# Strassen's seven products for half of the third gate-and-up pass of a macaron block on eight cores

## The diff under test

Pass 2 takes tiles 0 to 11 as before and tiles 12 to 23 as six quads, by the same seven products as pass 3. Their weight sums are made during the twelve ordinary tiles, from tiles that are loaded for that alone, two ring slots a quad; the sums for the remaining three quads of pass 3 are made during W1 of block 3, again from tiles loaded for them. The three activation sums that come first go into free buffers, and the last two overwrite their operands. The quads need room for their partial results, so two more tiles of x (10 and 11) are spilled to DRAM and read back, and `b2r` is read again. Wo's evictions of block 3 wait for the last product of gate and up. The stores of the first half of the output move from W1 to W2 of block 3, and the 48 weight conversions that GpSimd issues early on are spread otherwise. Waits and indices that follow from this are left out here.

```diff
-N_GS = 32
+N_GS = {2: 21, 3: 32}
 GS_W = 9 * 14 * 512
+FIRST_QUAD = {2: 6, 3: 3}
+LAST_QUAD = 12
+HALF0 = {2: 0, 3: 12}
+SUM_ORDER = (6, 7, 8, 9, 10, 11, 3, 4, 5)
...
-X_SUMS = (("B21-B11", "B21", "B11", "subtract"), ("B12-B22", "B12", "B22", "subtract"),
+X_SUMS = (("B12-B22", "B12", "B22", "subtract"), ("B21-B11", "B21", "B11", "subtract"),
           ("B11+B22", "B11", "B22", "add"), ("B11+B12", "B11", "B12", "add"),
           ("B21+B22", "B21", "B22", "add"))
+X_NAMES = [x[0] for x in X_SUMS]
...
-                   "B21-B11": (att, 0), "B12-B22": (att, 2048), "B11+B22": (big, 12288),
-                   "B11+B12": (big, 14336), "B21+B22": (b2r_bf, 0)}
-
...
+        att_f, Sf_bf = att.bitcast(F32), Sf.bitcast(BF16)
+        x_parts = {2: {"B11": (fmX, 0), "B21": (fmX, 2048), "B12": (fmZ, 0), "B22": (fmZ, 2048),
+                       "B12-B22": (b2r_bf, 0), "B21-B11": (Sf_bf, 0), "B11+B22": (lntm, 0),
+                       "B11+B12": (fmZ, 0), "B21+B22": (fmX, 2048)},
+                   3: {"B11": (fmY, 0), "B21": (fmY, 2048), "B12": (fmZ, 0), "B22": (fmZ, 2048),
+                       "B21-B11": (att, 0), "B12-B22": (att, 2048), "B11+B22": (big, 12288),
+                       "B11+B12": (big, 14336), "B21+B22": (b2r_bf, 0)}}
+
...
-        def c_buf3(hh):
-            if hh % 2:
-                return x_tm, 6144, 16384
-            return (x_tm, 4096, 16384) if hh % 4 == 0 else (fmX_f, 0, 2048)
+        def t_buf(ps, hh):
+            return x_tm, (12288 if ps == 2 else 0) + (hh % 2) * 2048, 16384
+
+        def c_buf3(ps, hh):
+            lh = hh - HALF0[ps]
+            if ps == 2:
+                return ((att_f, 0, 2048), (big_f, 6144, 8192), (x_tm, 10240, 16384),
+                        (big_f, 6144, 8192))[lh % 4]
+            return ((x_tm, 4096, 16384), (x_tm, 6144, 16384), (fmX_f, 0, 2048),
+                    (x_tm, 6144, 16384))[lh % 4]
 
...
-        def staged_sum(q, u):
+        def staged_sum(z, u):
+            if z >= 6:
+                return att[:, u * 1024:(u + 1) * 1024] if u < 4 else th_bf[:, 0:1024]
             if u == 4:
-                return lntm[:, (q % 2) * 1024:(q % 2 + 1) * 1024]
-            if q % 2:
+                return (lntm, aotm)[z % 2][:, 0:1024]
+            if z % 2:
                 return big[:, 12288 + u * 1024:12288 + (u + 1) * 1024]
             return att[:, u * 1024:(u + 1) * 1024]
...
+            def for_sums(z):
+                for m in range(2):
+                    sum_slot[(z, m)] = len(rows)
+                    rows.append((gu_b[2 * SUM_ORDER[z] + m], s_gs, 5 * (z + 1)))
+
+            def gates(ps):
+                marks[f"gs{ps}"] = len(rows)
+                p0, n = 7 * HALF0[ps], 7 * len(halves(ps))
+                o = (FIRST_QUAD[ps] - 3) * 14 * 512
+                for i in range(N_GS[ps]):
+                    rows.append((gs[:, o + i * SLOT:min(o + (i + 1) * SLOT, GS_W)], s_p,
+                                 p0 + min(4 * i + 4, n)))
...
+                    if b == 3 and i in (3, 7, 11):
+                        for_sums(6 + i // 4)
...
-            gu(2, 0, N_GU), wo(3), sdown(2), w1(3), w2(3)
+            marks["gu2_0"] = len(rows)
+            for i in range(STD2):
+                rows.append((gu_b[i], s_up, pair_no(2, 1, i) + 1))
+                if i % 2:
+                    for_sums(i // 2)
+            gates(2)
+            wo(3), sdown(2), w1(3), w2(3)
...
-            marks["gs"] = len(rows)
-            for i in range(N_GS):
-                rows.append((gs[:, i * SLOT:min((i + 1) * SLOT, GS_W)], s_p,
-                             min(4 * i + 4, 14 * (Q1 - Q0))))
+            gates(3)
...
+        sum_of = {n: z for (z, m), n in sum_slot.items()}
+        store_turn = {sum_slot[(0, 0)] + 7: 0}
+        for z in range(1, 6):
+            store_turn[sum_slot[(z, 0)] + 6] = z
+        for z in range(6, 9):
+            store_turn[sum_slot[(z, 0)] + (7, 7, 7)[z - 6]] = z
...
 
                 e.wait_ge(slots[n - RING][1], slots[n - RING][2])
-                q = (n - RING - marks["gu2_0"]) // 2
-                if Q0 <= q < Q1:
-                    e.wait_ge(s_gs, 5 * (q - Q0 + 1))
-                    e.wait_ge(s_gst[q % 2], stored(q))
+                if n - RING in sum_of:
+                    wait_stored(e, sum_of[n - RING])
+                if marks["gs2"] <= n < marks["gs2"] + N_GS[2]:
+                    wait_stored(e, (4 * (n - marks["gs2"]) + 3) // 14)
+                if n == marks["gs3"]:
+                    wait_stored(e, 7)
+                    wait_stored(e, 8)
...
                 load_slot(n)
-                if (n - marks["gu2_0"]) % 2 == 0 and Q0 <= (n - marks["gu2_0"] - 6) // 2 < Q1:
-                    q = (n - marks["gu2_0"] - 6) // 2
+                if n in store_turn:
+                    z = store_turn[n]
                     for r, (kind, (m, k), _, _, _) in enumerate(QUAD):
                         if kind == "sum":
                             u = QUAD_SUMS.index(r)
-                            e.wait_ge(s_gs, 5 * (q - Q0) + u + 1)
-                            src = staged_sum(q, u).rearrange("p (a c) -> p a c", a=2)
+                            e.wait_ge(s_gs, 5 * z + u + 1)
+                            src = staged_sum(z, u).rearrange("p (a c) -> p a c", a=2)
                         else:
-                            g = marks["gu2_0"] + 2 * q + m
+                            g = sum_slot[(z, m)]
                             e.wait_ge(s_ld[g % RING], 16 * ((g - SL_P2) // RING + 1))
                             src = bass.AP(ring, (g % RING) * SLOT + k * 512,
                                           [[RING * SLOT, 128], [1024, 2], [1, 512]])
-                        e.dma_start(gs_part(q, r), src).then_inc(s_gst[q % 2], 16)
+                        e.dma_start(gs_part(SUM_ORDER[z], r), src).then_inc(s_gst[z % 2], 16)
...
@@ -1092,6 +1144,18 @@
                     for t in range(4):
                         e.dma_start(x_sp[512 + t * 128:512 + (t + 1) * 128, :],
                                     xt(12 + t)).then_inc(s_sp3, 16)
+                if n == marks["gu2_0"] + 3:
+                    e.wait_ge(s_w2x, 24)
+                    e.wait_ge(s_xr0, 64)
+                    for t in range(2):
+                        e.dma_start(x_sp[t * 128:(t + 1) * 128, :], xt(10 + t)).then_inc(s_sp2, 16)
+                if n == marks["d2"] + 8:
+                    e.wait_ge(s_p, 84)
+                    e.dma_start(b2r[:, :], b2r_in).then_inc(s_b2r, 16)
+                    e.wait_ge(s_hq, 12)
+                    e.wait_ge(s_sp2, 32)
+                    for t in range(2):
+                        e.dma_start(xt(10 + t), x_sp[t * 128:(t + 1) * 128, :]).then_inc(s_xr2, 16)
                 if n == marks["d2"] + 20:
 
...
                                     x_sp[512 + t * 128:512 + (t + 1) * 128, :]).then_inc(s_xr3, 16)
-                if n == marks["w13"] + 12:
+                if marks["w23"] + 2 <= n < marks["w23"] + 10:
+                    t = n - marks["w23"] - 2
                     e.wait_ge(s_dx, 112)
-                    for t in range(8):
-                        e.dma_start(out[t * 128:(t + 1) * 128, :], xt(t)).then_inc(s_out, 16)
+                    e.dma_start(out[t * 128:(t + 1) * 128, :], xt(t)).then_inc(s_out, 16)
 
 
             for hf, half, pr, u in ((0, 1, 1, 0), (1, 0, 3, 0), (1, 1, 5, 0), (0, 0, 6, 0)):
...
@@ -1198,12 +1262,41 @@
             for j in range(4):
                 pool_ln_rstd(e, LN2, 0, j)
                 cast_piece(e)
+                if j < 2:
+                    cast_piece(e)
+            for i in range(3):
+                e.wait_ge(s_qk, 5 * i + 1)
                 cast_piece(e)
-            for i in range(4):
-                e.wait_ge(s_qk, 4 * i + 1)
-                cast_piece(e)
+            def quads(ps):
+                if ps == 3:
+                    e.wait_ge(s_out, 128)
+                else:
+                    wait_stored(e, 4)
+                    wait_stored(e, 5)
+                    e.wait_ge(s_sp2, 32)
+                for hh in halves(ps):
+                    t, c = t_buf(ps, hh), c_buf3(ps, hh)
+                    e.wait_ge(s_tc, 4 * hh + 4)
+                    n_free = 2 * ((hh - HALF0[ps]) // 2 - (hh + 1) % 2)
+                    if n_free > 0:
+                        e.wait_ge(s_hq, HALF0[ps] + n_free)
+                    e.tensor_tensor(one(c, 1, 2).rearrange("p (a c) -> p a c", a=2),
+                                    two(t, 0, 2), two(t, 1, 2), op=ALU.add).then_inc(s_cc, 1)
+                    if hh % 2:
+                        q = FIRST_QUAD[ps] + (hh - HALF0[ps]) // 2
+                        e.wait_ge(s_si, hh // 2 + 1)
+                        e.wait_ge(s_te, 4 * hh + 4)
+                        e.wait_ge(s_cc, hh + 1)
+                        for j in range(2):
+                            h, o = h_tile(ps, blocks_of(ps)[j], 2 * q)
+                            e.tensor_tensor(h[:, o:o + 1024], one(c, 2 * j, 2),
```

(171 more changed lines are left out.)

67 lines of the change are left out of this document (7 added, 60 removed).

## What the kernel has to compute

```python
x = batch                                           # (8, 2048, 1024): one (2048, 1024) a core
x = x + 0.5 * ffn(layernorm(x), w_gate, w_up, w_down)
x = x + attn(layernorm(x), Wq, Wk, Wv, Wo, omega, W1, b1, W2, b2, gamma, beta)
x = x + 0.5 * ffn(layernorm(x), w_gate, w_up, w_down)

def ffn(x, w_gate, w_up, w_down):                   # w_gate, w_up (3072, 1024), w_down (1024, 3072), int32
    gate = x @ (w_gate / 127).T
    up   = x @ (w_up / 127).T
    return (silu(gate) * up) @ (w_down / 127).T
```

## The kernel as it stood

| | value |
|---|---|
| time, median of 3 runs | 1741.98 us |
| the profiled execution's own time | 1738.01 us |
| its span on the slowest core | 1736.0 us |
| spans of the eight cores | 1728.5 to 1736.0 us |
| granted TensorE clock, by core | 0.998 to 1.000 |
| PE busy | 1715.2 us (99%) |
| DVE busy | 898.3 us (52%) |
| ACT busy | 482.5 us (28%) |
| POOL busy | 285.5 us (16%) |
| PE's share of the chain that ended last | 94% |
| DMA's share of that chain | 3% |
| bytes moved | 319.87 MB, mean 184 GB/s |

### One profiled run, no edit

How to read it: one execution, slowest core, us unless ns; L and a number is a source line. 1 busy time by engine, 2 the same in 40 slices (tenths; PEclk the granted TensorE clock), 3 DMA queues, 4 the chain that set the end, 5 groups by cost and what they waited for, 6 DMA issues and landing times.

```text
span 1736.0 us, 30156 instructions; the slowest of 8 cores (1728.5 to 1736.0 us)
## 1 busy us (share of the span) xinstructions
PE 1715.2 (99%) x9136; PEld 820.8 (47%) x9136; DVE 898.3 (52%) x1811; ACT 482.5 (28%) x1032; POOL 285.5 (16%) x397
## 2 busy tenths in 40 slices
PE   8999999989999999999999999999999999999999
PEld 5444444445554445544455445544444444444444
DVE  4132434247679455754476457834434830366765
ACT  3112101324431126422642155311110132035500
POOL 3011201001111011201020112100000020049910
PEclk9999999999999999999999999999999999999999
DMA  8999998998779976897689679875673696455445
GB/s 180 227 224 207 199 220 218 162 199 146 152 134 202 257 182 158 186 201 176 157 180 189 169 170 192 183 194 180 214 212 116 172 278 217 137 167 156 149 133 176
DMA packets 206346, 319.87 MB, mean 184 GB/s; under 512 B 121968, under 2 KB 138224, under 8 KB 206192
## 3 DMA queue, kind: packets, MB, share of 16 engines
q1 hardware_dynamic: 193376, 271.73, 58.3%
q0 software_dynamic: 12816, 46.21, 18.6%
HBM read 282.03 MB, written 77.86 MB: 207 GB/s over the span
## 4 chain that ended last, share of the span: by engine, by line
PE 94%; DMA 3%; DVE 1%; issue 1%; ACT 0%; SPq 0%; DVEq 0%; POOL 0%; ACTq 0%; POOLq 0%
PE d_ps L1265 30%; PE d_ps L1298 18%; PE d_ps L1321 17%; PE d_ps L1398 12%; PE d_ps L1502 5%; PE d_ps L1365 3%; PE a_ps L1365 3%; DMA ring<-gu_b 2%; DMA att<-att 1%; PE a_ps L703 1%; PE a_ps L801 1%; PE a_ps L704 1%; PE a_ps L755 1%; DMA ring<-gu_i 0%; PE a_ps L827 0%
## 5 line engine op out<-in xcount | busy, mean ns | idle before, releaser
L1265 PE MATMUL d_ps<-fmX,ring 128*128 128x512 bf16 x1136 | 259.2, 379 | 0.0
L1321 PE MATMUL d_ps<-ring,big 128*128 128x512 bf16 x1024 | 235.9, 379 | 0.1
L724 ACT ACTIVATE att<-a_ps,nmax 128x128 bf16<-128x128 f32 x512 | 146.5, 369 | 227.0 <-DVE nmax L711 200.0
L1265 PE MATMUL d_ps<-fmZ,ring 128*128 128x512 bf16 x864 | 200.3, 383 | 3.2 <-DMA ring<-gu_b 3.2
L1298 PE MATMUL d_ps<-fmZ,ring 128*128 128x512 bf16 x768 | 180.1, 379 | 0.1
L1265 PEld LDWEIGHTS d_ps<-fmX,ring 128*128 128x128 bf16 x1136 | 109.6, 98 | 126.4
L1570 ACT ACTIVATE th_t<-d_ps 128x512 f32<-128x512 f32 x107 | 63.9, 597 | 342.3 <-PE d_ps L1265 339.5
L1321 PEld LDWEIGHTS d_ps<-ring,big 128*128 128x128 bf16 x1024 | 95.0, 98 | 99.4 <-issue 0.4
L1298 PE MATMUL d_ps<-fmX,ring 128*128 128x512 bf16 x640 | 140.3, 379 | 0.0
L1265 PEld LDWEIGHTS d_ps<-fmZ,ring 128*128 128x128 bf16 x864 | 83.5, 99 | 100.6 <-issue 7.5
L1782 DVE SCALAR_TENSOR_TENSOR x_tm<-d_ps,x_tm 128x512 f32<-128x512 f32 x144 | 93.2, 684 | 48.5 <-PE d_ps L1398 48.5
(11 more groups left out here) (184 smaller groups left out, 2230.6 us busy)
## 6 DMA issues: line engine op xcount, KB each, us to landing
ring<-w_b SPq DMA_DIRECT2D x128, 512.0 KB, 4.6
ring<-d_c SPq DMA_DIRECT2D x63, 512.0 KB, 4.9
ring<-gu_b SPq DMA_DIRECT2D x58, 512.0 KB, 5.2
w_b<-w_f POOLq DMA_DIRECT2D x32, 512.0 KB, 8.7
ring<-gs SPq DMA_DIRECT2D x31, 512.0 KB, 3.7
ring<-gu_i POOLq DMA_DIRECT2D x24, 512.0 KB, 12.4
gu_b<-ring SPq DMA_DIRECT2D x24, 512.0 KB, 25.7
ring<-q_b SPq DMA_DIRECT2D x16, 512.0 KB, 5.6
```

The source lines that it names most:

```text
L724: r = e.activation(ftm[:, o + j * 128:o + (j + 1) * 128], p_of(t)[:, j * 128:(j + 1) * 128], AF.Exp, bias=nmax[:, (t % 2) * 4 + j:(t % 2) ...
L1265: r = e.matmul(d_ps[bank][:, :], ring[:, so + g * 1024 + k * 128:so + g * 1024 + (k + 1) * 128], xT[:, k * 512:(k + 1) * 512], start=(k == ...
L1321: r = e.matmul(d_ps[t][:, :], lhs[:, o:o + 128], ring[:, so + i * 512:so + (i + 1) * 512], start=(s == 0 and i == 0), stop=(s == n_slots - ...
```

## On the chip

The kernel now needs 0.78% more time.

The changed kernel is slower. Its time is 1.0078 times that of the kernel before, with a 95% interval of 1.0058 to 1.0098; on 1742 us that is 13.6 us more. The profiled execution took 1756.41 us, its span 1754.8 us on core 4. Five of the changed kernel's nine executions ran at a lower granted clock on one die or both; such executions are left out of every ratio here, for all kernels, and so the plain median of the nine, 1852.85 us (1752.57 to 2010.82), is not used.

What follows compares the result with a forecast made beforehand. TensorE was taken to bound the kernel where the change acts: 1742 - 10.4 (matmuls) + 2.2 (Wo wait) + 2 (DMA) = 1735.8 us. The prediction given was 1735.5 us, 1730 to 1745 in 8 cases of 10.

Steps and rivals of the forecast that it cites:

- The saving of 48 matmuls: Six quads of pass 2 go from 64 matmuls to 56; 48 at 0.216 us save 10.4 us, all on the path.
- The new wait in Wo: Wo's second half of columns needs its first bank evicted at 8.9 us but begins after 6.9 us; costs about 2 us.
- The ring runs some 20 us ahead, which should absorb most of it: Load queue's run-ahead absorbs most added DMA in half of pass 2 and W1; 1 to 3 us allowed for both.
- 300 GB/s, scaled up from a share of 0.59: DMA limit for half of pass 2, scaled from 178 GB/s; the needed 315 GB/s was thus called saturated.
- 26 MB: Half of pass 2 holds 12.6 MB of loads, 11 MB of stored sums, 3 MB of spilled x in 83 us.
- VectorE "has room": Added VectorE and ScalarE work fits: VectorE is busy 31.94 us of 83 in half of pass 2; no cost in the sum.
- The other side, named with 1750 us: Ring falls behind in half of pass 2 and W1, late VectorE evictions stop TensorE 8 to 10 us each; about 1750 us.
- the 0.13 given to slower: Whole kernel: chance 0.13 of being slower by over 0.3%, beside 0.57 for faster and 0.30 for within 0.3%.

## Review

### Why the prediction was wrong

It said 1735.5 us, within 1730 to 1745, and faster. The kernel became slower, by 13.6 us.

**The main cause.** The quads of pass 2 and three of pass 3 need weight sums, and these are made and stored by two streams that TensorE itself depends on, each working in order: the one queue that loads every weight into a ring of eight slots, and VectorE, which also reads the products out of the PSUM banks (the accumulators that matmuls write). The change puts into them loads of tiles for sums, the sums, their stores, and waits of each for the other and for stores to land. While the queue stands, weights do not come; while VectorE stands, banks do not come free. With all sums left out, the kernel was at 0.9937 of the time before, 11 us faster; with only W1's sums left out it was at 0.9997. By stages, as means over the eight cores, making, storing and loading the sums cost 22.2 us. Half of it, 11.2 us, is W1 of block 3, where TensorE uses up a slot in 3.45 us and waited for weights (66.5 us for 55.3). The other 11.0 us are in pass 2 and Wo, where TensorE waited for VectorE and never for a weight.

**The saving of 48 matmuls, 10.4 us: right.** With no sums made, pass 2 took 82.9 + 72.5 = 155.4 us on every core for 165.8 before, which is 10.4 us less. The quads did not hold themselves up.

**The new wait in Wo, about 2 us: right in size, in part by luck.** Wo's evictions wait for the last product of gate and up, and the forecast was one wait of 8.9 - 6.9 = 2.0 us halfway through Wo (its sum then took 2.2). Without sums Wo took 15.9 us for 13.8, so 2.1 us. But on core 4 the wait halfway was 1.1 us. Another of 0.6 us, which the forecast did not have, came at the fifth matmul, for VectorE to read a product of the last half out of its bank, and the rest is slower matmuls behind the waits.

**"The ring runs some 20 us ahead, which should absorb most of it", 1 to 3 us for half of pass 2 and W1 together: this step failed.** The two measured 17.1 us, 5.9 and 11.2. In W1 the prediction counted bytes against bandwidth and took the run-ahead as if the queue kept running. But the bytes by themselves were not the limit. With the same tiles loaded outside the ring, the same stores made from a ready buffer and no sums, W1 ran in 55.3 us on every core with 298 to 329 GB/s going through; in the changed kernel it stood still at 235 GB/s on core 4. So 300 GB/s, scaled up from a share of 0.59, is not where the DMA engines stop TensorE. Nor did 26 MB come into the half of pass 2: 243 GB/s over its 91.9 us are 22 MB, and with the start mended they passed at 270 GB/s with TensorE busy throughout.

**VectorE "has room", put at nothing: this step failed too.** Its busy time did leave room, 37.3 us of 91.9 in the ordinary half of pass 2. But it works in order, and it stood there 25.0 us for tiles to be loaded and 10.2 us for transposes, each time with the reads of TensorE's banks behind (core 4). TensorE waited 6.5 us for it, and not once for a weight load. The same goes for 5.1 us that the forecast did not have: 2.7 in the quads and 2.4 in Wo beyond the wait of 2.1. VectorE entered the quads late, after 6.9 us of waiting for the last sums' stores to land. That it and GpSimd stay behind for all twelve halves, so that Wo pays for it, is read from the traces; no run isolated it.

**How W1's 11.2 us divide.** With loads and stores in the ring but no waits for sums or stores, 2.4 us were left; 8.8 us are the waits'. Making the first five sums ahead of the layer norm took the queue's waits for sums away on the slowest core and gained only 1.9 us in the mean (64.6 for 66.5), as the stores still had to land (18.0 us of standing, three times) and the layer norm came later. The stores without the tile loads cost nothing, and the tile loads without the stores cost nothing: 2.4 us need both. With both, a weight load landed 8.3 to 10.3 us after its issue, for 5.5 to 6.7 us with either alone, and the tiles take two to four of the eight slots. Late landing alone is not enough: with the tiles outside the ring it was 8.5 to 9.5 us, and W1 lost nothing. The waits for landed stores were not taken away by themselves, so that their part of the 8.8 us is inferred from the queue's 17.2 us.

**The ordinary half of pass 2.** The loss there was a late start. On core 4 VectorE's first sum waited 10.2 us for the transposes of block 3's attention, which the queue had issued late because a spill of x held it until W2 of block 2 had ended (10.4 us). TensorE's longest wait for VectorE, 4.8 us, lies right there. With VectorE's wait moved to the second quad and the spill four loads later, the half took 83.8 us for 88.8, and 82.9, as before the change, on six of the eight cores.

**The other side, named with 1750 us,** was a ring that falls behind in both stages because the queue stands until sums are stored, and late evictions by VectorE that stop TensorE for 8 to 10 us in each. That is close to what happened, at 1755.6 us, with the two parts in different places: in W1 it was the weights, 11.2 us, in the half of pass 2 VectorE, 5.9 us. It deserved far more than the 0.13 given to slower. The trace had a sign of it: in the kernel before, VectorE already waited 14.0 us for stores of sums in pass 2, with a whole pass for nine quads, and W1 uses up slots twice as fast as pass 2.

```profile
DVE att L1942 <- DMA gs<-lntm: 7.2, 3, 2.7
DVE big L1942 <- DMA gs<-lntm: 6.8, 4, 1.9
```

### What to carry to other kernels

A queue that loads ahead for the busiest engine should hold no wait for anything that is not a free slot: count its standing time against the work that the ring holds, not its bytes against the bandwidth. Ask the same of an engine that empties the busiest engine's accumulators: its busy share says nothing of how long it stands, in order, at a wait with those reads behind it. Here 48 matmuls were worth 10.4 us, and the sums that made them possible cost 22.2. How fast a stage uses up slots mattered: with its start mended, the half of pass 2, at 6.9 us a weight slot, carried the making of the sums of six quads for 0.9 us, and W1, at 3.45 us, paid 11.2 for those of three. A buffer beside the ring made the same bytes free in W1, in a run that made no sums and so waited for none; with sums it is not shown.

### What was not expected of the hardware

- The DMA engines carried 326 GB/s over the 55.2 us of W1 on core 0, at a share of 1.05, when the tiles were loaded outside the ring, and TensorE ran at full clock without one wait. The kernel before had a share of 0.95 there at 272 GB/s, which looked full and was not.
- A wait costs twice. After waits of 7.88 and 3.71 us, 64 matmuls took 15.26 and 15.66 us, for 13.81 at full clock: the granted clock was 0.57 in the first 3.1 us behind the first wait, so most of the matmuls in that stretch ran at the lower level, 1.2 GHz, and it was 1.00 after that.
- VectorE got slower when GpSimd worked beside it. Sums are 0.68 us each, but four in a row took 8.96 us, most of it while GpSimd added `b2r` in W1:

```profile
1420.45 8.96 DVE L2028 TENSOR_TENSOR att<-ring 128x1024 bf16<-128x1024 bf16 x4
...
1432.96 2.50 DVE L2028 TENSOR_TENSOR att<-ring 128x1024 bf16<-128x1024 bf16 x4 [2.95 <-DMA gs<-th_t]
```

```profile
1417.64 10.62 POOL L975 TENSOR_TENSOR x_tm<-x_tm,b2r_s 128x1024 f32<-128x1024 f32 x4
```

The second group, four sums in 2.50 us, ran after GpSimd was through. The Trainium skill says in GPSIMD Engine Reference, section "1. Specifications", that GpSimd shares its SBUF interfaces with VectorE and that VectorE instructions with two SBUF inputs contend; the trace agrees, 8.96 us for 2.50.

Putting a 3.5 us memset on GpSimd gave the same sight (the run with W1's stores alone, core 0): a step of the layer norm on VectorE that takes 0.80 us took 3.93 beside it, and TensorE waited 1.1 us for VectorE behind it.

```profile
1362.16 3.51 POOL L1310 MEMSET att<- 128x4096 bf16 x1
1362.28 3.93 DVE L659 TENSOR_SCALAR big<-x_tm,mv,rstd 128x1024 bf16<-128x1024 f32 x1
1366.73 0.80 DVE L659 TENSOR_SCALAR big<-x_tm,mv,rstd 128x1024 bf16<-128x1024 f32 x1
```
